# Index load, gather, bias and low-rank products put in other places of a low-rank adapted linear layer

## The edit

The index is loaded on SyncE's queue after the second pair of tiles, and the bias last of pass 0's loads; before, GpSimd issued both once the first x tile was there. GpSimd gathers the first rows of `lora_b` right after those of `lora_a`; before, it did so after two of the four additions to A22. VectorE adds up h and splits b ahead of S1 and T1, and ScalarE's order follows. The bias of C11 moves from ScalarE's read of the h banks to VectorE's read of the g banks. In A22T4 and S4B22 the low-rank matmul of a bank follows that bank's last matmul; before, the four came after the whole product. At the first of a product's four steps over k, the first three (or two) banks get all three matmuls of that step before the last bank gets its first.

```diff
@@ -216,6 +216,8 @@
             for k in range(HALF):
                 load_x(0, B21, k)
                 load_w(1, k, a12(k))
+                if k == 1:
+                    sp.dma_start(idx_sb[:], idx.to_broadcast([P, BATCH])).then_inc(idx_loaded, 16)
             for k in range(HALF):
                 load_w(0, k, a11(k))
                 load_x(0, B11, k)
@@ -227,6 +229,7 @@
                     load_x(0, B12, k)
             for k in range(HALF):
                 load_x(0, B22, k)
+            sp.dma_start(bias_sb[:], bias).then_inc(bias_loaded, 16)
             for s in range(SUPERS):
                 for j in range(HALF):
@@ -295,12 +298,9 @@
                 nc.gpsimd.tensor_tensor(b_raw[:, 0:HALF * P], b_raw[:, 0:HALF * P], b_raw[:, HALF * P:], ALU.subtract
                                         ).then_inc(b_diffed, 1)
-            pool.wait_ge(x_loaded[B21][0], 16)
-            pool.dma_start(idx_sb[:], idx.to_broadcast([P, BATCH])).then_inc(idx_loaded, 16)
-            pool.dma_start(bias_sb[:], bias).then_inc(bias_loaded, 16)
             pool.wait_ge(at_made, 3)
             gather_a(0, 0)
+            gather_b(0, 0)
             pool.wait_ge(ident_made, 1)
             for k in range(HALF):
                 pool.wait_ge(w_loaded[0][k], 16)
@@ -308,8 +308,6 @@
             for k in range(HALF):
                 pool.wait_ge(w_loaded[3][k], 16)
                 nc.gpsimd.tensor_tensor(diagonal(a22, k), diagonal(a22, k), ident[:], ALU.add).then_inc(a22_added, 1)
-                if k == 1:
-                    gather_b(0, 0)
             gather_a(0, 1)
             gather_b(0, 1)
@@ -372,8 +370,7 @@
                     act.wait_ge(h_done, 12 * s + j + 1)
                     if s >= 1:
                         act.wait_ge(fa_stored[j], s * 3 * 16)
-                    nc.scalar.activation(fa[:, j, :], h[j][:], ACT.Identity, bias=bias_sb[:, j:j + 1]
-                                         ).then_inc(h_read, 1)
+                    nc.scalar.activation(fa[:, j, :], h[j][:], ACT.Copy).then_inc(h_read, 1)
             def f2(s):
                 for j in range(HALF):
@@ -400,16 +397,15 @@
                 act.wait_ge(x_loaded[B11][k], 16)
                 high_x(0, A11B11, k)
             h_first(0, 0)
+            b_sign(0, 0)
+            hs_high(0, 0)
             act.wait_ge(s1_done, 1)
             high_w(S1T1, PAIRS[0])
-            b_sign(0, 0)
-            hs_high(0, 0)
             act.wait_ge(t1_done, 1)
             high_x(0, S1T1, PAIRS[0])
-            act.wait_ge(bias_loaded, 16)
-            fh(0)
             act.wait_ge(s1_done, 2)
             high_w(S1T1, PAIRS[1])
+            fh(0)
             act.wait_ge(t1_done, 2)
             high_x(0, S1T1, PAIRS[1])
             h_first(0, 1)
@@ -427,6 +423,7 @@
             high_x(0, S3T3, PAIRS[0])
             act.wait_ge(s3_done, 1)
             high_w(S3T3, PAIRS[0])
+            act.wait_ge(bias_loaded, 16)
             f2(0)
             act.wait_ge(t3_done, 2)
             high_x(0, S3T3, PAIRS[1])
@@ -598,7 +595,8 @@
                 for j in range(HALF):
                     dve.wait_ge(g_done, 16 * s + j + 1)
                     dve.wait_ge(h_read, 12 * s + j + 1)
-                    nc.vector.tensor_tensor(fa[:, j, :], g[j][:], fa[:, j, :], ALU.add).then_inc(g_read, 1)
+                    nc.vector.scalar_tensor_tensor(out=fa[:, j, :], in0=g[j][:], scalar=bias_sb[:, j:j + 1],
+                                                   in1=fa[:, j, :], op0=ALU.add, op1=ALU.add).then_inc(g_read, 1)
             def c22(s):
                 for j in range(HALF):
@@ -643,17 +641,19 @@
             for k in range(HALF):
                 low_w(A11B11, k)
                 low_x(0, A11B11, k)
+            add_h(0, 0)
+            split_b(0, 0)
+            hs_low(0, 0)
             make_s1(0)
-            add_h(0, 0)
             make_t1(0, 0)
-            hs_low(0, 0)
-            split_b(0, 0)
             make_s1(1)
+            low_x(0, S1T1, PAIRS[0])
+            low_w(S1T1, PAIRS[0])
             make_t1(0, 1)
-            for k in PAIRS:
-                low_x(0, S1T1, k)
-                low_w(S1T1, k)
+            low_w(S1T1, PAIRS[1])
+            dve.wait_ge(bias_loaded, 16)
             c11(0)
+            low_x(0, S1T1, PAIRS[1])
             add_h(0, 1)
             for i in range(2):
                 make_t2(0, i)
@@ -727,7 +727,17 @@
                 return nc.tensor.matmul(bank[j][:], w_low(p, k)[:, j * P:(j + 1) * P], x_high(s, p, k),
                                         start=False, stop=(k == HALF - 1), skip_group_check=p in ONTO)
-            def product(s, p, bank, js, free=None, again=False, more=False, done=None):
+            def low_rank(c, half, j, bank, done):
+                tile = half * HALF + j
+                nc.tensor.matmul(bank[j][:], b_rows[:, c, tile * P:(tile + 1) * P], hs[:, c, :],
+                                 start=False, stop=True, skip_group_check=True).then_inc(done, 1)
+            def low_rank_ready(s, c):
+                pe.wait_ge(hs_lo_done, ROWS * (2 * s + c + 1))
+                pe.wait_ge(b_split, 2 * s + c + 1)
+            def product(s, p, bank, js, free=None, again=False, more=False, done=None, adapter=None):
@@ -735,29 +745,31 @@
                     pe.wait_ge(x_hi_done[p], x_made(s, p, k))
                     if s == 0:
                         pe.wait_ge(w_hi_done[p], w_made(p, k))
-                    for j in js:
-                        if k == 0 and free is not None and free[1] + j + 1 > 0:
-                            pe.wait_ge(free[0], free[1] + j + 1)
-                        first = high(s, p, k, j, bank, start=(k == 0 and p not in ONTO))
-                        if j == js[0] and (k == 0 and not again and (s > 0 or p > 0) or k > 0 and not more):
-                            first.then_inc(ring_read, 1)
-                        if k == HALF - 1:
-                            pe.wait_ge(x_lo_done[p], x_made(s, p, k))
-                            high_low(s, p, k, j, bank)
-                            if s == 0:
-                                pe.wait_ge(w_lo_done[p], w_made(p, k))
-                            last = low_high(s, p, k, j, bank)
-                            if done is not None:
-                                last.then_inc(done, 1)
-                    if k < HALF - 1:
+                    if k == HALF - 1:
+                        groups = [(j,) for j in js]
+                    elif k == 0 and len(js) > 1:
+                        groups = [js[:-1], js[-1:]]
+                    else:
+                        groups = [js]
+                    for group in groups:
+                        for j in group:
+                            if k == 0 and free is not None and free[1] + j + 1 > 0:
+                                pe.wait_ge(free[0], free[1] + j + 1)
+                            first = high(s, p, k, j, bank, start=(k == 0 and p not in ONTO))
+                            if j == js[0] and (k == 0 and not again and (s > 0 or p > 0) or k > 0 and not more):
+                                first.then_inc(ring_read, 1)
                         pe.wait_ge(x_lo_done[p], x_made(s, p, k))
-                        for j in js:
+                        for j in group:
                             high_low(s, p, k, j, bank)
                         if s == 0:
                             pe.wait_ge(w_lo_done[p], w_made(p, k))
-                        for j in js:
-                            low_high(s, p, k, j, bank)
+                        for j in group:
+                            last = low_high(s, p, k, j, bank)
+                            if k == HALF - 1 and adapter is not None:
+                                low_rank(*adapter, j, bank, done)
+                            elif k == HALF - 1 and done is not None:
+                                last.then_inc(done, 1)
             def h_of(s, c):
                 for row in range(ROWS):
@@ -814,12 +817,8 @@
                     low_rank(1, 1, j, h, h_done)
                 product(s, S3T3, g, every, free=(g_read, 16 * s + 4), done=g_done)
-                product(s, A22T4, g, every, free=(g_read, 16 * s + 8))
-                for j in every:
-                    low_rank(0, 1, j, g, g_done)
-                product(s, S4B22, h, every, free=(h_read, 12 * s + 4))
-                for j in every:
-                    low_rank(1, 0, j, h, h_done)
+                product(s, A22T4, g, every, free=(g_read, 16 * s + 8), done=g_done, adapter=(0, 1))
+                product(s, S4B22, h, every, free=(h_read, 12 * s + 4), done=h_done, adapter=(1, 0))
 def build(nc, arrays, shapes):
...
```

More of the change, by code:

```diff
@@ L774, in h_of @@
                 last.then_inc(hp_done, 1)
[L776 to L783, removed]
             pe.wait_ge(warm_made, 1)
```

## The program it belongs to

```python
x: (8, 256, 1024) float32     # 8 requests of 256 tokens
W: (1024, 1024), b: (1024,), lora_As: (32, 1024, 16), lora_Bs: (32, 16, 1024)
idx: (8,)                     # the adapter of each request
base_out = jnp.einsum('bti,oi->bto', x, W) + b
lora_h   = jnp.einsum('bti,bir->btr', x, lora_As[idx])
lora_out = jnp.einsum('btr,bro->bto', lora_h, lora_Bs[idx])
return x + base_out + lora_out * (32 / 16)
```

## The kernel as it stood

| what | value |
|---|---|
| time, median of 3 runs | 190.76 us (189.83 to 190.99) |
| the profiled execution | 191.0 us, of which the span of the trace is 189.2 us |
| TensorE matmul busy | 177.6 us (94% of the span) |
| VectorE, ScalarE, GpSimd busy | 116.1, 73.3, 24.4 us |
| granted TensorE clock, in tenths, 40 slices of 4.73 us | 9 or more in all but the eighth (6) and the last |
| idle of TensorE's weight load at 75.19 us, for ScalarE's read of the fourth g bank (line 367) | 0.49 us |
| landing of the index, from its issue | 7.7 us |

### Profiler output for the unedited kernel

The page is one execution under the profiler, slowest core; times in us unless marked ns, Lnnn a source line. Parts: engine busy times, 40 slices in busy tenths (PEclk is TensorE's granted clock), DMA queues, the critical chain, the costliest instruction groups (busy, mean ns, idle before and its releaser), DMA issues.

```text
span 189.2 us, 2290 instructions
## 1 busy us (share of the span) xinstructions
PE 177.6 (94%) x852; PEld 139.6 (74%) x852; DVE 116.1 (61%) x151; ACT 73.3 (39%) x99; POOL 24.4 (13%) x30
## 2 busy tenths in 40 slices
PE   7969993999999999999999999999999999999990
PEld 5747582768888887888866868868888888788870
DVE  3647984989999999950337209259992275520014
ACT  4215526730665859427402211390440735225000
POOL 1229560327003000000003020000000000000000
PEclk9999999699999999999999999999999999999998
DMA  6999990209101223597309700005000000502305
GB/s 179 301 356 391 384 362 27 107 5 288 49 0 23 88 86 141 210 261 269 148 0 278 280 0 0 0 3 222 2 0 0 3 0 0 222 0 98 129 0 222
DMA packets 12555, 24.28 MB, mean 128 GB/s; under 512 B 1536, under 2 KB 1536, under 8 KB 12544
## 3 DMA queue, kind: packets, MB, share of 16 engines
q1 hardware_dynamic: 11520, 20.98, 32.4%
q0 software_dynamic: 1024, 3.15, 4.9%
HBM read 15.74 MB, written 8.39 MB: 128 GB/s over the span
## 4 chain that ended last, share of the span: by engine, by line
PE 75%; DMA 9%; SPq 5%; ACT 3%; DVE 3%; issue 2%; POOL 1%; DVEq 0%; ACTq 0%
PE g L723 13%; PE g L727 13%; PE g L719 13%; PE h L719 10%; PE h L723 10%; PE h L727 10%; DMA w_raw<-w 5%; DMA b_raw<-lora_b,b_at 4%; SPq L211 3%; ACT fa L367 3%; PE h L778 2%; SPq L208 2%; PE h L771 2%; DVE fb L613 2%; PE g L771 1%
## 5 line engine op out<-in xcount | busy, mean ns | idle before, releaser
L334 ACT ACTIVATE x_hi<-x_sb 128x1024 fp32r<-128x1024 f32 (+1 forms) x32 | 30.3, 951 | 49.1 <-PE h L719 13.2
L509 DVE TENSOR_TENSOR x_lo<-x_sb,x_hi 128x1024 fp32r<-128x1024 f32 (+1 forms) x20 | 20.3, 1020 | 20.2 <-ACT x_hi L334 20.1
L719 PE MATMUL g<-x_hi,w_hi 128*128 128x512 f32 x96 | 30.6, 399 | 0.0
L727 PE MATMUL g<-x_hi,w_lo 128*128 128x512 f32 x96 | 30.1, 395 | 0.0
L719 PE MATMUL h<-x_hi,w_hi 128*128 128x512 f32 x64 | 22.0, 415 | 2.0 <-DVE w_hi L631 1.6
L509 DVE TENSOR_TENSOR x_over<-x_sb,x_hi 128x1024 fp32r<-128x1024 f32 x12 | 14.7, 1223 | 13.3 <-ACT x_hi L334 13.3
L719 PEld LDWEIGHTS g<-x_hi,w_hi 128*128 128x128 f32 x96 | 18.2, 191 | 4.6 <-issue 0.8
L727 PEld LDWEIGHTS g<-x_hi,w_lo 128*128 128x128 f32 x96 | 18.4, 192 | 3.9
L723 PE MATMUL g<-x_lo,w_hi 128*128 128x512 f32 x64 | 20.7, 399 | 0.0
L723 PE MATMUL h<-x_lo,w_hi 128*128 128x512 f32 x64 | 20.1, 390 | 0.0
L727 PE MATMUL h<-x_hi,w_lo 128*128 128x512 f32 x64 | 20.1, 389 | 0.0
(11 more groups left out here) (69 smaller groups left out, 238.2 us busy)
## 6 DMA issues: line engine op xcount, KB each, us to landing
x_sb<-x SPq DMA_DIRECT2D x32, 256.0 KB, 5.4
out<-fa SPq DMA_DIRECT2D x24, 256.0 KB, 2.3
w_raw<-w SPq DMA_DIRECT2D x16, 256.0 KB, 7.9
out<-fb SPq DMA_DIRECT2D x8, 256.0 KB, 2.2
a_raw<-lora_a,a_at POOLq DMA_INDIRECT x8, 4.7
b_raw<-lora_b,b_at POOLq DMA_INDIRECT x4, 6.1
idx_sb<-idx POOLq DMA_DIRECT2D x1, 4.0 KB, 7.7
bias_sb<-bias POOLq DMA_DIRECT2D x1, 4.0 KB, 7.0
```

Source lines behind the costliest of these rows:

```text
L334: nc.scalar.activation(x_high(s, p, k), x_source(p, k), ACT.Copy).then_inc(x_hi_done[p], 1)
L509: nc.vector.tensor_tensor(x_low(s, p, k), x_source(p, k), x_high(s, p, k).bitcast(F32), ALU.subtract).then_inc(x_lo_done[p], 1)
L719: return nc.tensor.matmul(bank[j][:], w_high(p, k)[:, j * P:(j + 1) * P], x_high(s, p, k), start=start, stop=False, skip_group_check=p in ...
L727: return nc.tensor.matmul(bank[j][:], w_low(p, k)[:, j * P:(j + 1) * P], x_high(s, p, k), start=False, stop=(k == HALF - 1), skip_group_ch ...
```

## Measured

The edit saved 5.1% of the run time.

The changed kernel takes 180.91 us, median of four runs (180.63 to 181.42), against 190.72 us before: a ratio of 0.9487, 95% interval 0.9446 to 0.9528, 9.8 us less. This ratio and the later ones leave out executions in a slow state (one of the kernel before), so they are not quite the quotients of the medians beside them. The profiled execution took 181.42 us, its span is 179.6 us (189.2 before, 9.6 less). TensorE's matmuls are busy 174.7 us, 97% of the span; VectorE 117.4, ScalarE 73.2, GpSimd 24.8 us. The granted clock is 9 or more tenths in all 40 slices.

The account below looks back on a forecast made before the run. TensorE was taken to bound the kernel, busy 177.6 of 189.2 us. Savings of 1.6 + 3.2 + 2.0 + 1.4 + 0.8 + 1.1 = 10.1 us led to 180.8 us, 178.8 to 184.5 in 8 of 10 cases.

Parts of the forecast that it names:

- The waits for the index and for b: First product and first low-rank products: TensorE's 1.6 us for copied weights and 3.2 us for b's split both go.
- the forecast's 21 and 28: Start of the kernel: b should land near 21 us, its operands be there before A11B11's three banks end, near 28 us.
- The index term: First product: with the index there before VectorE comes to it, TensorE's 1.6 us wait for VectorE's copied weights goes.
- The slow steps behind the wait: After the wait for b's split: about ten matmuls stepped by 0.43 instead of 0.23 us; those 2 us go.
- The start of the kernel as a whole: First terms together: 1.6 us for the index, 3.2 us for b, 2.0 us of slow steps.
- VectorE keeps only one or two microseconds ahead: VectorE's chain to S2T2: small lead as S1 and T1 start later against TensorE; part may be lost, no size given.
- The join of the passes: Between the passes: the fourth bank waits 1.89 us for three VectorE reads; overlapping them with the product saves about 1.4 us.
- The two A22T4 starts: Both A22T4 starts: the new order at the first k saves 0.4 us at each, 0.8 us in the sum.
- The end: Kernel's end: four reads take 2.48 us; three then overlap the product, saving 1.1 us after the pipeline's latency.
- The slower outcome: b's gather among tile loads delays A11 and A22; TensorE waits in A11B11 and for S1T1: 193 us; slower's chance 0.03.

## Afterwards

### Why the prediction was right

The main cause of the 9.8 us: in the first 35 us TensorE stood 3.2 us for the operands of its first low-rank product, and ran slowly for about 1.5 us behind that wait, because GpSimd gathered b's rows only behind two additions to A22, whose tiles land late. The chain before the change has the tile's transfer, the addition that waited for it, and then the gather at 21.83 us:

```profile
11.73 8.89 DMA w_raw<-w
...
20.69 0.99 POOL w_raw L310
```

With that gather alone moved ahead of the additions the kernel took 186.52 us beside 190.82 (ratio 0.9802), of which I put at most 0.6 us down to an index that happened to land earlier in that run. The early index pays only on top of the gather: alone it gave a ratio of 0.9972, which is not clear of noise, while putting it back late in the whole change costs 3.3 us (184.18 against 180.91), 1.5% by the ratios. Low-rank products behind their banks give 2.5 us, also 1.5% (183.37 us with the low-rank products put back behind the whole product). The 2.0, 1.5 and 1.5% come near the 5.1% measured, but they are no full account: the first was measured on the kernel before, the other two on the changed one, and the order of the banks at a product's first step, which the traces put at 1.2 us over three joins, is not among them. That order and the bias's move have no run of their own, and the new order of VectorE and ScalarE gave no effect clear of noise (182.01 us without it). By places the traces add up: 6.2 us by the second step of S3T3, 0.4 at each A22T4, 1.4 between the passes and 1.3 at the end, together 9.7 beside 9.6 us of span.

The prediction was 180.8 us and the time 180.91, by a sum of 10.1 us where the spans differ by 9.6. The steps:

- *The waits for the index and for b, 1.6 and 3.2 us, go.* They went: b's rows landed near 19.7 us and the last operand was made by 25.2 us, ahead of the forecast's 21 and 28. The index term was mis-sized: TensorE begins its first x A product 3.0 us earlier, not 1.6. The gather of a came earlier as well, which ends a 0.4 us wait, and the first product's first step took 2.8 instead of 3.5 us. What made that step slower before is open; the new order of the banks is not needed for it, as the step took 2.8 us too where only the gather was moved.
- *The slow steps behind the wait, 2 us, go.* The mechanism was right, the size a little high. Behind the 3.2 us wait seven matmuls, not ten, stepped by 0.43 us and an eighth by 0.32, about 1.5 us, and the window from 35 to 36 us has a granted clock of 0.50, the lower of TensorE's two levels (1.2 of 2.4 GHz); after the change they step by 0.23 us. The Trainium skill, TensorE: Matmul & The Clock Gate, section "Wait — 56ns, not 53.3ns?", gives 426.7 and 215.7 ns from start to start for 512 columns at the two levels. The traces here agree at the lower level with 0.43 us; at the upper they have 0.227 us (0.68 us for three), about 5% more than the page, and the measurement decides.
- *The start of the kernel as a whole, 6.8 us* (the sum of these three terms). It won 8.0 us by the second x A product.
- *VectorE keeps only one or two microseconds ahead, so part may be lost.* This was said and not priced, and it is the term that the sum lacks: of the 8.0 us 1.8 were given back by S3T3. VectorE is busy 5.00 of 5 us from 50 to 60 us. With S2's subtractions cut to 8 of 512 columns the stretch from S1T1 to S3T3's second step took 25.74 us, as before the change (25.73), instead of the changed kernel's 27.33 (26.97 in another trace with the same program up to there): VectorE's work was the limit. What the new order of VectorE, h and the split ahead of S1 and T1, wins is in good part lost at the same limit: with the old order the second x A product came 2.0 us later, but TensorE then ran that stretch in 26.0 us, and S3T3's second step came only 0.5 us later than in the changed kernel's trace, 1.3 us later than in that other one.
- *The join of the passes, 1.4 us.* Measured 1.44, of which the low-rank products' place gave 1.1 and the order at the first k 0.4.
- *The two A22T4 starts, 0.8 us.* Measured 0.39 and 0.44.
- *The end, 1.1 us.* Measured 1.3 from the last product's second step (13.69 us to the end before, 12.38 after): three of the four last reads run beside the product.

So the result came out at the forecast partly because two misses offset: the start won 1.2 us more than forecast, and 1.8 us of it were lost again, nearly all to VectorE. The slower outcome that the prediction named, b's rows delaying the tiles of A11 and A22, did not come: no wait over 0.3 us is left behind the warm-up.

### What to carry to other kernels

Follow the chain behind a wait to the instruction that issues the late transfer: a gather that needs only an index should not stand in program order behind work that waits for big loads. Two waits in a row do not add up: removing the first (1.6 us, for the index) alone moved its time into the second (4.5 instead of 3.2 us, for b's rows), and it paid only once the second was gone. When a wait at the bottleneck goes, price the engine that comes next by its busy time in that stretch, and let the last reads of a bank run beside the work on the other banks.

### What the runs showed of the hardware

- TensorE's granted clock stayed at 1.00 around waits of 1.2, 1.4 and 2.4 us in three traces; in the two with waits of 3.2 and 4.5 us it fell to 0.50. With the 4.5 us wait (26.9 to 31.4 us) the clock was already 0.66 in the window from 29 to 31 us, so it fell while the engine stood; with the 3.2 us wait (30.0 to 33.2 us) it was still 1.00 up to 34.0 us and 0.50 from 34.2, so it fell when the engine was at work again. It does not fall in each execution: three of the 19 executions of the kernel before that were timed beside the experiments had a mean granted clock of 1.000 and spans of 187.4, 187.4 and 188.1 us, against 0.987 and 189.2 us in the profiled one.
- The index landed 4.8 us after its issue by SyncE at 2.6 us, and 7.7 us after its issue by GpSimd at 4.3 us, so 4.6 us earlier in all, though it is 4 KB. The Trainium skill, DMA: Bandwidth & Descriptors, section "Issuing engines are not separate DMA queues", says that transfers run on the same DMA engines whichever of SyncE, ScalarE and GpSimd issues them. No run here separates the queue from the earlier issue.
- Some instructions of VectorE and GpSimd took longer where they stood side by side: in the changed kernel a 128x1024 subtraction of VectorE took 1.68 us at 36.30, beside a GpSimd subtraction and then a gather, against 1.23 us at 28.99, beside a gather alone; and a GpSimd addition took 1.48 us at 25.23, beside S1 and T1, against 0.47 at 20.23. But VectorE's half of S1 at 25.16, beside that same slow addition, kept 1.23 us. That the two slow each other is not shown: no run takes one of them away.
